# Four layers of gated attention and experts: set-up work moved between stages, and one root on another engine

## What was changed

Four things are changed. (1) The functions that clear, mark and mask for the 16-head attention are defined earlier and called at the end of the stages `l0_inputs` and `l2_inputs`; `attention16` then has no such work for its first two blocks in any layer (`ahead = 2`). The order of TensorE's instructions stays, with the three fillers at the start in layer 3 alone. (2) `place_results`, which makes the rows to which results are scattered in layers 2 and 3, is called by VectorE at the start of `experts` and no longer at the end of `ffn_inputs`; the first scatter, and in layer 2 the second copy of the keys on ScalarE (which writes where other work reads), wait for it. (3) In layer 2's `experts` the reciprocal root of the last chunk, a pow on GpSimd before, is a square root on ScalarE, a reciprocal and one Newton step on VectorE; a dummy root earlier loads its table. (4) At the end of layer 1's attention two of the four filler products are left out.

```diff
@@ l0_inputs, GpSimd
-                    g.wait_ge(s_const, 1)
+                    clear_maxima(g)
+                    clear_values(g).then_inc(s_const, 1)
+                    g.wait_ge(s_const, 2)
+                    for i in range(2):
+                        mark_values(g, i)
                     norm.gpsimd(g)
+                    g.wait_ge(s_ev, 1)
+                    for b in range(2):
+                        mask_block_keys(g, k_ab, b)
@@ l2_inputs, GpSimd
                     g.tensor_scalar(l3q, l3q, 0.125, None, ALU.mult)
+                    g.wait_ge(s_t[1], NC)
+                    clear_maxima(g)
+                    clear_values(g).then_inc(s_add, 1)
+                    g.wait_ge(s_add, 2)
+                    for i in range(2):
+                        mark_values(g, i)
+                    g.wait_ge(s_keys, 2)
+                    for b in range(2):
+                        mask_block_keys(g, k_ab, b)
@@ attention16
-            ahead = 0 if rms is None else 2
+            ahead = 2
...
-                    if not ahead:
-                        clear_maxima(gp).then_inc(s_zero, 1)
-                        clear_values(gp).then_inc(s_wide, 1)
-                        gp.wait_ge(s_wide, 1)
-                        for i in range(2):
-                            mark_values(gp, i).then_inc(s_wide, 1)
...
-                    for b in range(ahead, 2):
-                        mask_keys(b)
...
-                    if ahead:
+                    if rms is not None:
                         busy(pe, 3, pv_bank)
@@ place, the end of ffn_inputs on VectorE
-            if scattered:
-                place_results(v, ch, nt, choices, tokens)
@@ experts, GpSimd
                     def scatter(j):
                         g.wait_ge(s_yc, j + 1)
+                        if j == 0:
+                            g.wait_ge(s_rows, 1)
...
-                    if layer != 3:
-                        for c in range(NC):
-                            root(c)
+
+                    for c in range({0: NC, 2: NC - 1, 3: 0}[layer]):
+                        root(c)
@@ experts, ScalarE
                         s.wait_ge(s_key, 1)
+                        s.wait_ge(s_rows, 1)
                         s.activation(ctxT[:], ctxT[:], ACT.Identity, scale=spare[:, 0:1], bias=spare[:, 2:3])\
...
                     if layer == 2:
+                        s.activation(tiny[:, 0:1], ident[:, 0:1], ACT.Sqrt)
+                        last = slice(NB - TPC, NB)
                         for c in range(NC):
+                            if c == NC - 1:
+                                s.wait_ge(s_var, NC)
+                                s.activation(less_mean[:, last, 1], rstd[:, last, 1], ACT.Sqrt).then_inc(s_sqrt, 1)
                             s.wait_ge(s_nt, c + 1)
                             s.activation(qT[:, c * CH:(c + 1) * CH], ps[c][:], ACT.Copy)
@@ experts, VectorE
+                    if layer in SCATTERED:
+                        place_results(v, ch, nt, choices).then_inc(s_rows, 1)
...
+                    def reciprocal_root(c):
+
+                        cols = slice(c * TPC, (c + 1) * TPC)
+                        var, r, m = rstd[:, cols, 1], rstd[:, cols, 0], less_mean[:, cols, 0]
+                        v.wait_ge(s_sqrt, 1)
+                        ch.link(v.reciprocal(r, less_mean[:, cols, 1]))
+                        ch.link(v.tensor_tensor(m, r, r, ALU.mult))
+                        ch.link(v.tensor_tensor(m, m, var, ALU.mult))
+                        ch.link(v.tensor_scalar(m, m, -0.5, 1.5, ALU.mult, ALU.add))
+                        ch.link(v.tensor_tensor(r, r, m, ALU.mult))
+
                     def scale_chunk(c):
-                        v.wait_ge(s_root, c + 1)
+                        if layer == 2 and c == NC - 1:
+                            reciprocal_root(c)
+                        else:
+                            v.wait_ge(s_root, c + 1)
@@ attention_l1, TensorE
-                        if i >= NB + 2:
+                        if NB + 2 <= i < NB + 4:
                             busy(pe, 1, 0)
```

More of the change, by code:

```diff
@@ L349, in first_loads, with wide_values, clear_maxima, clear_values @@
             sp.dma_start(b2[:], a["l2_b2"]).then_inc(s_w["b"], 16)
-        def zero_values(g):
-            return g.memset(kv[:, 4096:8192], 0.0)
+        def wide_values(i):
+            return kv[:, 3072 + i * 512:3072 + (i + 1) * 512]
+        def clear_maxima(gp):
+            return gp.memset(kv[:, 2560:3072], 0.0)
+        def clear_values(gp):
+            return gp.memset(kv[:, 3072:4096], 0.0)
+        def mark_values(gp, i):
+            return gp.memset(strided(wide_values(i)[:, 8:512], [(64, 8), (48, 2), (1, 1)]), 1.0)
+        def mask_block_keys(gp, keys, b):
+            by4 = kv[:, b % 2 * 512:(b % 2 + 1) * 512].rearrange("p (m j k) -> p m j k", m=2, j=2)
+            k_b = keys[:, :, b * P:(b + 1) * P].unsqueeze(2).broadcast_to([P, 2, 2, P])
+            m_b = mask4.rearrange("p (m j) -> p m j", m=2).unsqueeze(3).broadcast_to([P, 2, 2, P])
+            return gp.tensor_tensor(by4, k_b, m_b, ALU.mult)
         def l0_inputs():
@@ L440, in l2_inputs @@
                 sem("bias_added"))
+            s_keys = sem("keys_copied")
             s_k, s_kb, s_v, s_ve, s_q, s_qb = (sem("keys"), sem("keys_biased"), sem("values"), sem("values_copied"),
@@ L577, in turned @@
                             s.wait_ge(s_t[i], c + 1)
-                            s.activation(dst[:, c * CH:(c + 1) * CH], ps[first_bank + c][:], ACT.Identity,
-                                         scale=col[g_], bias=col[b_])
+                            ins = s.activation(dst[:, c * CH:(c + 1) * CH], ps[first_bank + c][:], ACT.Identity,
+                                               scale=col[g_], bias=col[b_])
+                            if i and c == 0:
+                                ins.then_inc(s_keys, 1)
                     norm.scalar(s, xn[:])
@@ L601, in build @@
         EPS, RMS_EPS = 1e-5, 1e-6
[L603 to L619, removed]
         def attention16(keys, values, out_w, gate, scale, rms=None):
             older = len(stage_sems)
-            s_zero, s_wide, s_km, s_s, s_mx, s_t, s_qa, s_qm, s_sc, s_exp, s_vp = (
-                sem("cleared"), sem("values_cleared"), sem("keys_masked"), sem("scores"), sem("maxima"),
+            s_km, s_s, s_mx, s_t, s_qa, s_qm, s_sc, s_exp, s_vp = (
+                sem("keys_masked"), sem("scores"), sem("maxima"),
                 sem("maxima_turned"), sem("queries_joined"), sem("queries_masked"), sem("turned_scores"),
@@ L829, in maxima @@
                         v.wait_ge(s_s, 2 * b + h + 1)
-                        if b < 2 and h == 0 and not ahead:
-                            v.wait_ge(s_zero, 1)
                         if b >= 2:
@@ L908, in place_values @@
                     def place_values(b):
-                        if b < 2 and not ahead:
-                            s.wait_ge(s_wide, 3)
                         if b >= 2:
@@ L1230, in invert, with place_results @@
                     ch.link(v.tensor_scalar(token_of[:, 0:n], at, 0.0, None, ALU.max))
-                return tokens
-        def place_results(v, ch, n, choices, tokens):
+        def place_results(v, ch, n, choices):
+            tokens = kv[:, 1696:1696 + n]
             own, empty = kv[:, 1800:1800 + n], kv[:, 1840:1840 + n]
@@ L1239, in place_results @@
                                            op0=ALU.add, op1=ALU.mult))
-            ch.link(v.scalar_tensor_tensor(out=row_of[:, 0:n], in0=tokens, scalar=float(P), in1=own,
-                                           op0=ALU.subtract, op1=ALU.add))
+            return v.scalar_tensor_tensor(out=row_of[:, 0:n], in0=tokens, scalar=float(P), in1=own,
+                                          op0=ALU.subtract, op1=ALU.add)
         def chunk_row(row, c):
@@ L1254, in find_tokens, with place @@
             ins.then_inc(done, 1)
-        def place(v, ch, choices, both, counted, seen, found, scattered):
+        def place(v, ch, choices, both, counted, seen, found):
             kk = choices * E
@@ L1303, in place @@
                 ch.link(v.tensor_copy(slots[:, k * NB:(k + 1) * NB], stat[:, 10, :]))
-                tokens = invert(v, ch, nt, k, k == choices - 1, stat[:, 10, :], seen, found)
+                invert(v, ch, nt, k, k == choices - 1, stat[:, 10, :], seen, found)
             ended = work[:, 256:256 + nt * E].rearrange("p (t e) -> p t e", e=E)
@@ L1426, in _ @@
                         v.tensor_tensor(src, src, over(b_row["g2"], NB), ALU.mult).then_inc(s_rows, 1)
-                    place(v, ch, CHOICES[layer], both3, s_cnt, s_seen, s_found, layer in SCATTERED)
+                    place(v, ch, CHOICES[layer], both3, s_cnt, s_seen, s_found)
                     if layer == 0:
@@ L1575, in experts @@
             s_bias, s_chain, s_done = sem("biased"), sem("vector_step"), sem("chunk_done")
+            s_rows = sem("result_rows_made")
```

(2 more changed lines are left out.)

## What the kernel has to compute

```python
x = x + tanh(g_xattn[0]) * L0_xattn(ctx, ctx, layernorm(x))       # 16 heads of 8
x = x + tanh(g_ffn[0])   * L0_ffn(layernorm(x))                   # shared part and 8 experts, 1 choice
x = x + tanh(g_xattn[1]) * L1_xattn(ctx, layernorm(x), mask)      # 8 heads of 64
x = x + tanh(g_ffn[1])   * L1_ffn(layernorm(x))                   # quantised
x = x + tanh(g_xattn[2]) * L2_xattn(layernorm(x), ctx)            # 16 heads of 8, heads normed
x = x + tanh(g_ffn[2])   * L2_ffn(layernorm(x))                   # 8 experts, 2 choices, low-rank terms
x = x + tanh(g_xattn[3]) * L3_xattn(layernorm(x), ctx, ctx)       # 16 heads of 8
x = x + tanh(g_ffn[3])   * L3_ffn(layernorm(x))                   # attention of 16 heads, 8 experts

def layernorm(x, eps=1e-5):
    return (x - mean(x)) / sqrt(var(x) + eps)
```

## Baseline

| | us |
|---|---|
| three runs | 1267.99, 1268.47, 1278.28 (median 1268.47) |
| profiled execution | 1276.75, its span 1274.7, granted clock 0.933 |
| TensorE busy | 1090.1 (86%) |
| VectorE busy | 779.2 (61%) |
| ScalarE busy | 557.3 (44%) |
| GpSimd busy | 631.6 (50%) |
| layer 2's experts, VectorE 128x4 TENSOR_SCALAR (L1910) | 0.17 each |
| same stage, last pow of GpSimd (L1634) | 835.44 to 836.47 |
| same stage, last scaling of VectorE ends | 837.62 |
| same stage, last ScalarE copy (L1830) | 838.83 to 839.43 |
| layer 1's attention, last GpSimd work (L2336) ends | 470.07 |

### Profiler output for the unedited kernel

The page is one execution under the profiler, slowest core; times in us unless marked ns, Lnnn a source line. Parts: engine busy times, 40 slices in busy tenths (PEclk is TensorE's granted clock), DMA queues, the critical chain, the costliest instruction groups (busy, mean ns, idle before and its releaser), DMA issues. The chain is left out here.

```text
span 1274.7 us, 24889 instructions
## 1 busy us (share of the span) xinstructions
PE 1090.1 (86%) x8714; PEld 726.9 (57%) x8714; DVE 779.2 (61%) x1875; ACT 557.3 (44%) x1630; POOL 631.6 (50%) x768
## 2 busy tenths in 40 slices
PE   5899889579999979879998887878978999988783
PEld 3466545367787746635664444435656877755352
DVE  4586534656777767857848344547845767654623
ACT  4354334144554533334541544115645667761152
POOL 3467254534665660414750677515745676650374
PEclk9999789689999989999998899979988999997897
DMA  9200123100000000400010311300000000000113
GB/s 320 82 3 2 46 39 64 50 1 1 2 2 1 2 1 1 141 1 2 2 34 1 106 52 51 90 1 2 2 2 1 2 2 2 2 1 1 52 51 96
DMA packets 34695, 41.84 MB, mean 33 GB/s; under 512 B 3624, under 2 KB 28464, under 8 KB 33760
## 3 DMA queue, kind: packets, MB, share of 16 engines
q1 hardware_dynamic: 29056, 27.73, 7.0%
q0 software_dynamic: 5376, 11.02, 3.5%
q10 hardware_dynamic: 144, 1.50, 0.3%
HBM read 30.28 MB, written 9.96 MB: 32 GB/s over the span
## 5 line engine op out<-in xcount | busy, mean ns | idle before, releaser
L320 PE MATMUL bank<-small 128*128 128x512 f32 x278 | 145.1, 673 | 14.1 <-PEq L1340 9.0
L921 ACT ACTIVATE work<-bank 128x1024 f32<-128x1024 f32 x96 | 98.3, 1024 | 123.3 <-PE bank L741 123.3
L836 DVE TENSOR_REDUCE kv<-bank 128x8 f32<-128x1024 f32 x96 | 117.0, 1224 | 56.6 <-PE bank L732 56.6
L1620 POOL DMA_INDIRECT oT_s<-token_rows,token_of x88 | 87.5, 995 | 128.0 <-POOLq L1340 90.7
L732 PE MATMUL bank<-kv,qT 32*128 32x512 f32 x384 | 106.5, 658 | 7.0 <-POOL kv L619 7.0
L320 PEld LDWEIGHTS bank<-small 128*128 128x128 f32 x278 | 57.7, 217 | 81.2 <-issue 80.2
L689 POOL TENSOR_TENSOR kv<-kv,small 128x512 f32<-128x512 f32 x48 | 50.1, 1044 | 104.8 <-DVE kv L844 104.8
L2314 POOL TENSOR_TENSOR work<-work,tiny 128x512 f32<-128x512 f32 x64 | 66.1, 1043 | 72.4 <-DVE tiny L2168 72.4
L2719 ACT ACTIVATE work<-bank,tiny 128x128 f32<-128x128 f32 x256 | 92.1, 430 | 13.7 <-DVE tiny L2649 13.7
L2782 POOL TENSOR_TENSOR kv<-arena_b 128x640 f32<-128x640 f32 x32 | 48.7, 1544 | 76.9 <-DVE arena_b L2638 76.9
L1793 ACT ACTIVATE oT_s<-bank 128x128 f32<-128x128 f32 x88 | 24.4, 277 | 115.0 <-PE bank L1713 114.3
(11 more groups left out here) (408 smaller groups left out, 2816.8 us busy)
## 6 DMA issues: line engine op xcount, KB each, us to landing
arena_a<-in_l_w_dram SPq DMA_DIRECT2D x2, 1024.0 KB, 11.0
work<-in_l_rows_dram SPq DMA_DIRECT2D x1, 2048.0 KB, 9.3
kv<-sorted_y SPq DMA_DIRECT2D x8, 256.0 KB, 4.3
sorted_y<-kv SPq DMA_DIRECT2D x6, 256.0 KB, 2.3
small<-in_small_dram ACTq DMA_DIRECT2D x1, 1468.5 KB, 7.0
oT_s<-token_rows,token_of POOLq DMA_INDIRECT x88, 2.6
two_T<-in_ctxT_dram SPq DMA_DIRECT2D x1, 1024.0 KB, 11.9
arena_a<-in_l_gate_dram SPq DMA_DIRECT2D x1, 1024.0 KB, 9.2
```

The source lines that it names most:

```text
L320: pe.matmul(ps[bank][:], ident, wsq[:, 0:4, :].rearrange("p n d -> p (n d)"), start=True, stop=True)
L836: v.tensor_reduce(at, banks[:, 2 * h:2 * h + 2, :].rearrange("p g (j k) -> p g j k", j=4), AX_X, ALU.max, negate=True).then_inc(s_mx, 1)
L921: s.activation(prob[b % 2][:, h * 1024:(h + 1) * 1024], banks[:, 4:6, :].rearrange("p g k -> p (g k)"), ACT.Exp, scale=scale)\
L1620: g.indirect_dma_start(tile_in[:, j % GROUP, :], None, token_rows[layer], bass.IndirectOffsetOnAxis(ap=token_of[:, j:j + 1], axis=0))\
```

## Expected

Only what ends a stage or delays the next one's first product was taken to count: 5.2 + 1.8 + 2.6 + 2.5 + 0.5 = 12.6 us, so 1268.5 becomes about 1256 us, range 1249 to 1263.

## Timing with the edit

New time over old: 0.9953, so close to no change.

In one comparison on the same chips the changed kernel took 1268.63 us (median of 20 runs, 1261.86 to 1272.93) against 1274.61 us before (20 runs, 1267.99 to 1280.73): a ratio of 0.9953, interval 0.9934 to 0.9973, or 6.0 us. The forecast was a ratio of 0.990. The median of the three runs that it started from, 1268.47, lies at the low end of the kernel's spread.

The account below looks back on a forecast made before the run.

Parts of the forecast that it names:

- The fillers' term: End of layer 1's attention: two filler products of 3.40 us run past the last vector work; leaving them out gains 2.6 us.
- the loss of clock: Layer 1's feed-forward and both attention starts: without fillers, 12 us more products at half clock, 1271 us; over 1% slower 0.03.
- The last root: End of layer 2's experts: GpSimd closes the stage late; moving its last pow gains net 2.5 us, small VectorE steps costing 0.8.
- The half microsecond of clock: After the root's change TensorE idles less, so three fillers, in 5.02 us at half clock, may run faster: 0.5 us.
- The masks: Start of layers 0 and 2's attention: GpSimd's clearing, marking and masking moves into the stage ahead; 2.6 us each, 5.2 together.
- The result rows: Choosing stages of layers 2 and 3: four row steps end VectorE's work; moved to the expert stage's start, 0.9 us twice, 1.8.
- The base: Whole kernel before the change: taken as 1268.5 us, from which the forecast gains were subtracted.

## Afterwards

### Why the prediction was wrong

What the change gained came mostly from clearing, marking and masking a stage ahead: alone that made the kernel 1265.89 us against 1271.23. The forecast was 12.6 us in all: four gains of 12.1 us together, and 0.5 us of clock. The main cause of the shortfall, as far as the runs show it: one of the four gains was given back at once. Two filler products of TensorE at the end of layer 1's attention held the stage's end by 2.6 us, and leaving them out was counted as 2.6 us. Left out alone they made the kernel 1273.18 us against 1271.23, ratio 1.0009 (0.999 to 1.0029). The full change with just these two put back took 1262.14 us against 1271.23, ratio 0.9919 (0.989 to 0.9947), a gain of 10.3 us; without them it was measured at 6.0 us (1268.63 against 1274.61) and once more at 8.5 us (1264.51 against 1275.12). These three come from separate comparisons, each with its own runs of the kernel before.

**The fillers' term had the wrong mechanism.** The forecast asked only which engine ended the stage: TensorE's two fillers at 472.70, GpSimd's last work at 470.07. It named the loss of clock as a way to a slower kernel but put it at nothing in the sum. In the traces the feed-forward stage behind took 40.96 or 40.97 us in all four kernels with the fillers and 43.19 to 43.83 in the four without: 2.2 us and more back of the 2.6. In the kernel before and in the changed one the clock had fallen in the thin tail of the attention (0.55 over 465 to 470 before, 0.50 over 460 to 463.73 after). With the two fillers TensorE ran on in products until 472.70 and was at full clock from the next stage's start (1.00 over 472.84 to 476.40); without them it entered that stage at half clock and stayed there (0.52 over its first 5.9 us). The half clock is the cost, whatever runs in it: with that stage's own two fillers also taken out, its first hidden products took 1.7 us each and the stage 43.83 us. The attention and the feed-forward stage together average 249.0 us in the four kernels with the attention's fillers and 248.7 in the four without, a gain of 0.3.

The Trainium skill, "TensorE: Matmul & The Clock Gate", Part 1, says that the default state is the throttled one, the half clock, and that activity releases it. The trace agrees: the stage that TensorE entered from products it had just run began at 1.00 and the other at 0.52.

**The last root was mis-sized.** The forecast for taking the last reciprocal root of layer 2's expert stage off GpSimd was net 2.5 us: GpSimd, not ScalarE, ends that stage, and five small VectorE steps cost 0.8 us. (Its own rows give more, 843.37 less 839.43 less 0.8, or 3.1; and GpSimd's last pow moves 5.55 us ahead, from 835.44 to 829.89 in the kernel before, and not 4.5, which is its idle time.) The first half is right. With the old root GpSimd's drain, the instruction with which it closes a stage, ended at 843.09 and the engines were released at 843.21; in the changed kernel it ends at 828.89, and ScalarE's last copy, at 833.15, ends the stage. But the new square root stands on ScalarE behind the copy of the chunk before, and so it starts 2.3 us after its variance is there (826.72 to 828.98). VectorE scales the last chunk 3.5 us after the variance, in place of 1.2 us before: 2.3 us were lost, not 0.8. The release came 3.78 us behind ScalarE's last copy before (839.43 to 843.21) and comes 0.13 us behind it now (833.15 to 833.28); less the 2.3 us lost, that saves 1.4. The stage takes 139.9 to 140.5 us in five kernels with the new root and 141.3 to 141.9 in three without, 1.4 us less on average. The root alone made the kernel 1271.5 us, ratio 0.9991 (0.9965 to 1.0018), a gain that the time doesn't resolve. An earlier place for the square root was not tried.

**The half microsecond of clock**, counted for fillers of layer 3's attention that might run faster after a shorter wait, did not come: they took 5.02 us before and 4.70 to 5.46 in the five kernels with the new root. The attention takes 95.3 to 98.1 us in all eight traces, 97.0 on average with the new root and 96.7 without.

**The masks were right in mechanism; in the stages they are worth more than forecast.** The forecast gave 5.2 us, 2.6 for each of the two attentions, counted from GpSimd's first clearing to the first scores. From the release of the engines to the first scores it took 3.06 us in layer 0 and 3.69 in layer 2, more than the 2.68 and 2.69 from the first clearing on, since GpSimd itself started late (33.03 for a release at 32.65, 567.39 for one at 566.39); now it takes 0.16 us. The two attentions became 2.7 and 4.6 us shorter on average, the last partly because its first fillers ran at full clock (1.98 or 1.99 us in all five kernels with this part, 3.09 to 3.67 in the three without). By itself this part took 1265.89 against 1271.23 us, 5.7 us (ratio 0.9955, 0.9934 to 0.9977): most of what the change gains. The interval, 2.9 to 8.4 us, holds the forecast's 5.2 as well as the 7.3 that the two attentions show. A stage that no term touched moved as well: layer 0's choosing stage, right behind the first attention, took 43.3 to 43.5 us in the three kernels without this part and 38.9 to 41.8 in the five with it (40.0 on average), where it spent 7 to 17 us at half clock in place of 20.5; the expert stage behind it gave 2.4 of these 3.4 us back.

**The result rows fit the forecast, but were not run alone.** The four steps that make the rows for the scatter were to give 0.9 us at the end of each of two choosing stages. The engines are released 0.37 us after VectorE's last step in both kernels (701.41 to 701.78 before, 692.75 to 693.12 after), so what leaves the end of its queue there shortens the stage. Layer 2's choosing stage went from 37.57 to 36.6 or 36.7 us in three of the four kernels with this part; the fourth, the changed kernel's own profile, took 41.22, with 15.5 us at half clock against 1.8 to 10.3 in the three. Layer 3's went down by 0.6 us on average, less than the 1.3 us by which it differs among kernels without this part. The steps now run beside the first fetch of tiles and delay nothing: GpSimd's first fetch comes 0.8 us after the release, as before.

**The base.** The forecast took 1268.5 us for the kernel before, from three runs. Its median over 20, 31 and 11 runs was 1274.61, 1271.23 and 1275.12 us. So of the 12.6 us between the forecast 1256 and the measured 1268.63, the base makes 6.1 and the missing gain 6.5.

The terms as the stages show them, 7.3 us for the masks, 1.4 for the root, 0.3 for the fillers and about 1.6 for the result rows, add up to 10.6 us. The measured 6.0 and 8.5 us are less. The share of time at half clock differed: by span times twice the missing clock, 154 us on average before, 160 in the 20 runs of the changed kernel, 152 in the 6 later ones, 144 with the fillers back, and 167 with nothing but the fillers left out. The rise in the last, 13 us with some 6 either way, is clear of the spread, and its trace places 3.5 us of such a rise in the two stages named above; where the rest falls is not shown. The 152 us of the later runs are no rise over the 154 of the kernel before beside them, so that leaving the fillers out costs clock in the rest of the changed kernel too stays open. With it stays open where the 2 to 5 us went by which the measured gains fall short of the stages' 10.6.

### What to carry to other kernels

A filler product at the end of a stage is not paid for by that stage alone: before taking it out, read the granted clock and the first products of the next stage, and charge what they cost at half clock. When work moves to another engine, look at what stands ahead of it in that engine's queue; a square root that needs only VectorE's variance was held up by a copy that needed TensorE. Set-up work that the first product of a stage waits for is worth moving, measured from the release of the engines and not from the start of the set-up.

### What the runs showed of the hardware that was not expected

GpSimd's drain at a stage's end grows with the indirect DMAs that it issued in that stage. The three drains of the expert stages, shortest, median and longest, and their first and last starts, in the kernel before:

```profile
L1614 POOLq DRAIN  x3: 4422/5182/7686, 257.5 to 1259.3; - x3
```

and in the changed one:

```profile
L1615 POOLq DRAIN  x3: 4420/5186/7682, 252.7 to 1248.8; - x3
```

Each includes the last instruction, which was still running when the drain was issued. Counted from that instruction's end they take 3.35, 3.99 and 6.62 us behind 40, 48 and 80 indirect DMAs (a gather and a fetch back or a scatter for each tile or block), about 0.083 us for each; at the end of layer 0's attention, a stage in which GpSimd issued none, the drain ends 0.06 us behind its last instruction. Three points in one kernel are not a law, but the same values return in all eight traces to 0.02 us. The early last pow is worth something only because of this.

The time of one and the same kernel spread over 11 us, and it went with the share of half clock: over the 20 runs of the changed kernel the correlation of time with mean granted clock is -0.95, from 1261.86 us at 0.941 to 1272.93 us at 0.931. A fit gives 0.33 us of time for each microsecond at half clock, and 0.23 over the 31 runs of the kernel before. The Trainium skill, "TensorE: Matmul & The Clock Gate", Part 1, calls the number of products that run cold at a kernel's start run-variable and advises not to fit to a specific cold count. Here the time at half clock inside the kernel varies from run to run in the same way, and a single pair of profiles (10.3 us apart here) can't size a change of 6 us.
